# A new order of the opening stage, and gate inputs of the first chunk made in the last half group

## The edit

The first load of samples is split over two DMA queues. The warming transposes are 26 instead of 14. The step size (`dtrow`, `dtsum`) comes ahead of the first group's even and odd parts; each half's square root and arctangent is a call of its own, placed among the Newton half steps; eight of these instead of nine stand ahead of the first half group. The second half of the second group's transposes moves into the first half group, and its spectra come two pieces later there. The gate banks are 3 and 1 (r, z) and 4 and 5 (c). The scan uses one bank for both parities of chunk, its states are held twice, and its input is one product instead of two. Banks, seeds and inputs of r and z of the first chunk are made in the last half group. The first step leaves out the products of the zero state's high part.

```diff
-WARM = 14
-EARLY = 9
+WARM = 26
+EARLY = 8
+GATE_BANKS = 3, 1, 4, 5
+BITS_AT, SEEDS_AT, INPUTS_AT = 3, (3, 4), 5
+SPECTRA_LATE = 2
...
-        ps_s = [bank(0, 128, CT // 2), bank(3, 128, CT // 2)]
+        ps_s = bank(0, 128, 2 * CT).rearrange("p (q k b) -> p q k b", q=2, k=CH)
...
-            load(0)
+            sp.dma_start(x_sb[0:64, 0, :], x[0:NB // 2, 0:CP, :]).then_inc(x_in[0], 16)
...
+            act.dma_start(x_sb[64:128, 0, :], x[NB // 2:NB, 0:CP, :]).then_inc(x_in[0], 16)
             act.dma_start(dtrow[:], log_dt.rearrange("(a d) -> a d", a=1)).then_inc(dt_in, 16)
...
                 abs_im(0, h)
+                if h == 0:
+                    magnitude(0, 0)
             newton(0)
-
-            magnitude(0)
+            magnitude(0, 1)
             newton(1)
             load_table(1, ACT.Arctan)
             newton(2)
...
-            for i in range(3, EARLY):
-                newton(i)
+            newton(3)
+            arctangent(0, 0)
             copy_patches(1, 0)
-            arctangent(0)
+            newton(4)
+            arctangent(0, 1)
             load_table(2, ACT.Gelu)
+            newton(5)
...
-            copy_patches(1, 1)
+            for i in range(6, EARLY):
+                newton(i)
...
-            even_odd(dve, v, 0)
-            for h in range(2):
-                copy_patches(0, h)
-
             dve.wait_ge(su_act, 1)
             v.tensor_scalar(dtrow[:], dtrow[:], 1e-4, 1.0, ALU.max, ALU.min).then_inc(su_dve, 1)
             dve.wait_ge(su_dve, 1)
             v.reduce_sum(dtsum[:], dtrow[:], AX).then_inc(su_dve, 1)
+            even_odd(dve, v, 0)
+            for h in range(2):
+                copy_patches(0, h)
...
             add_rows(NG - 1)
-            stack_transition()
...
+            pe.wait_ge(su_dve, 11)
+            pe.wait_ge(bf_ident, 4)
+            pe.wait_ge(im_read, 1)
+            newton(0)
...
+            def ssm_input(c):
+                mm(ps_s[:, c % 2].rearrange("p k b -> p (k b)"), BbarT[:].rearrange("p c n -> p (c n)"),
+                   xlnT[:, c * CT:(c + 1) * CT], start=True, stop=False, skip_group_check=True)
...
+            def set_bits(b):
+                mm(bank(b), ident_bf[:], w_first[:, 0].rearrange("p k h -> p (k h)"), start=True,
+                   stop=True).then_inc(bits_set, 1)
...
+                    if n == 0 and m == 0:
+                        transposes(1, 1)
+                    if n == 0 and m in (SPECTRA_LATE, SPECTRA_LATE + 2):
+                        spectra(g, (m - SPECTRA_LATE) // 2)
...
+                    if n == NG - 1 and m == BITS_AT:
+                        pe.wait_ge(wp_done[0], 4)
+                        pe.wait_ge(ast_done, 5)
+                        for b in GATE_BANKS[0:2]:
+                            set_bits(b)
+                    if n == NG - 1 and m == INPUTS_AT:
+                        for i in range(2 * KH):
+                            gate_inputs(0, i)
...
-                    recur_hi(c, j, 0, h_hi[:, :, 1])
+                    if not start_of_all:
+                        recur_hi(c, j, 0, h_hi[:, :, 1])
...
-                    if scan_3 and j == CH - 3:
-                        ssm_input(c + 3, 0)
-                    if scan_2 and j == CH - 2:
+                    if scan_3 and j == CH - 2:
+                        pe.wait_ge(s_done, CH * (c + 3))
+                        ssm_input(c + 3)
+                    if scan_2 and j == CH - 1:
                         ssm_out(c + 2, False)
```

More of the change, by code:

```diff
@@ L172, in audio_tower @@
         BbarT = sb("BbarT", [DM, NCOPY, N])
-        states = sb("states", [128, CT])
+        states = sb("states", [128, 2, CT])
         s_stack = sb("s_stack", [128, NB], F16)
@@ L227, in audio_tower @@
         ps_out, ps_row = bank(6), bank(7)
-        ps_rz = [ps[:, 4 + g, :].rearrange("p (q m t b) -> p q m t b", q=2, m=KH, t=CH) for g in range(2)]
-        ps_c = [bank(b, 128, KH * CT).rearrange("p (m t b) -> p m t b", m=KH, t=CH) for b in (6, 1)]
+        ps_rz = [bank(b).rearrange("p (q m t b) -> p q m t b", q=2, m=KH, t=CH) for b in GATE_BANKS[0:2]]
+        ps_c = [bank(b, 128, KH * CT).rearrange("p (m t b) -> p m t b", m=KH, t=CH) for b in GATE_BANKS[2:4]]
         def gate_columns(g, c):
             return ps_c[c % 2] if g == 2 else ps_rz[g][:, c % 2]
-        ps_s = [bank(0, 128, CT // 2), bank(3, 128, CT // 2)]
+        ps_s = bank(0, 128, 2 * CT).rearrange("p (q k b) -> p q k b", q=2, k=CH)
         ps_a = bank(1, 128, 128)
@@ L243, in audio_tower @@
         dft_in = sem("dft_in")
-        parts_done = sem("parts_done")
+        parts_done = [sem(f"parts_done{g}") for g in range(NP)]
         w1_in = sem("w1_in")
@@ L371, in blocked @@
                 return True
-            if n in (0, 2, 4) and (m, slot) == (SQRT_PIECE + 2, 0):
+            if n in (2, 4) and (m, slot) == (SQRT_PIECE + 2, 0):
+                return True
+            if (n, m, slot) == (1, 1, 0):
                 return True
@@ L392, in newton_bank @@
             at = [key[0] for key, j in SLOTS.items() if j == i]
-            b = 2 if at and (at[0] % 2) else 7
+            b = 3 if i < EARLY else 2 if at[0] % 2 else 7
             return bank(b, 128, N), bank(b, 128, 2 * N)
@@ L419, in even_odd @@
             xs = x_sb[:, g, :].rearrange("p (s n) -> p s n", s=NS)
-            eng.wait_ge(x_in[g], 16)
+            eng.wait_ge(x_in[g], 16 if g else 32)
             ops.tensor_copy(even[:, g, :, 0:KP + 1:KP], xs[:, :, 0:KP + 1:KP])
@@ L423, in even_odd @@
             return ops.tensor_tensor(odd[:, g], xs[:, :, 1:KP], xs[:, :, 2 * KP - 1:KP:-1],
-                                     ALU.subtract).then_inc(parts_done, 1)
+                                     ALU.subtract).then_inc(parts_done[g], 1)
         def scan(v, dst):
@@ L481, in _ @@
             pool.memset(expo_ln[:], -0.5).then_inc(consts, 1)
-            for z in (Xn[:], DY[:], step_w[:], AbarT[:].rearrange("p c n -> p (c n)"), states[:]):
+            for z in (Xn[:], DY[:], step_w[:], AbarT[:].rearrange("p c n -> p (c n)"),
+                      states[:].rearrange("p q t -> p (q t)")):
                 pool.memset(z, 0.0).then_inc(consts, 1)
@@ L564, in _ @@
             fold(0)
-            pool.wait_ge(parts_done, 2)
+            pool.wait_ge(ang_done, 1)
             even_odd(pool, pool, 2)
@@ L619, in abs_im, with magnitude, arctangent @@
                 a.activation(half_of(absim[:, g, :], h), half_of(imag[:, g, :], h), ACT.Abs).then_inc(absim_done, 1)
-            def magnitude(g):
-                for h in range(2):
[L623 to L630, removed]
+            def magnitude(g, h):
+                act.wait_ge(power_done, 2 * g + h + 1)
+                a.activation(half_of(tile(magT, g), h), half_of(power, h), ACT.Sqrt).then_inc(mag_done, 1)
+            def arctangent(g, h):
+                v = half_of(absim[:, g, :], h)
+                act.wait_ge(tang_done, 2 * g + h + 1)
+                a.activation(v, v, ACT.Arctan).then_inc(atan_done, 1)
             def load_table(i, f):
@@ L668, in _ @@
             a.activation(bo_bc[:], bank(2)[:, 2 * DM:3 * DM], ACT.Copy).then_inc(su_act, 1)
[L669 to L670 removed]
+            newton(3)
+            arctangent(0, 0)
             copy_patches(1, 0)
[L672 removed]
+            newton(4)
+            arctangent(0, 1)
             load_table(2, ACT.Gelu)
+            newton(5)
             act.wait_ge(bias_psum, 1)
             a.activation(biasT[:], bank(4)[:, 0:32], ACT.Copy).then_inc(su_act, 1)
[L676 removed]
+            for i in range(6, EARLY):
+                newton(i)
             def ssm_tanh(c, k):
                 act.wait_ge(s_psum, CH * c + k + 1)
[L680 to L681 removed]
+                a.activation(states[:, c % 2, k * NB:(k + 1) * NB], ps_s[:, c % 2, k, :],
                              ACT.Tanh, scale=1.0 / S_SCALE).then_inc(s_done, 1)
@@ L685, in ssm_high @@
                 act.wait_ge(s_done, CH * c + k + 1)
-                a.activation(s_stack[:], states[:, k * NB:(k + 1) * NB], ACT.Copy,
+                a.activation(s_stack[:], states[:, c % 2, k * NB:(k + 1) * NB], ACT.Copy,
                              scale=H_SCALE).then_inc(shi_done, 1)
@@ L731, in _ @@
                     serial(n, m, 0)
+                    serial(n, m, 1)
                     act.wait_ge(hid_psum, p + 1)
@@ L736, in _ @@
                         copy_x2T(0)
-                    serial(n, m, 1)
+                    if n == NG - 1 and m in SEEDS_AT:
+                        act.wait_ge(bits_set, 2)
+                        for i in range(KH):
+                            seed_gate(0, KH * (m - SEEDS_AT[0]) + i)
                     serial(n, m, 2)
@@ L740, in _ @@
                         copy_xT(n - 1)
+                    if n == 0 and m == 0:
+                        copy_patches(1, 1)
                     if n % 2 == 0 and g < NP:
-                        if m == 1:
+                        late = SPECTRA_LATE if n == 0 else 0
```

(127 more changed lines are left out.)

1 line of the change is left out of this document (removed).

## The program it belongs to

```python
# tokenizer: 8 x 64 x 1000 samples, patches of 200
fr = jnp.fft.rfft(x.reshape(B, C, S, 200), axis=-1)
feats = jnp.concatenate([jnp.abs(fr), jnp.angle(fr)], axis=-1)      # 101 + 101
h = gelu(feats @ W1 + b1) @ W2 + b2                                 # 202 -> 808 -> 128, 320 tokens
# state space: 32 states
inv_term = jnp.linalg.inv(I - 0.5 * dt * A)
A_bar, B_bar = (I + 0.5 * dt * A) @ inv_term, dt * (inv_term @ B)
state = tanh(state @ A_bar.T + ub_t)                                # 320 steps
h = h + (states @ C.T + ln(h) * D) @ W_out.T + b_out
# gated recurrence: 256 wide, 320 steps
z = sigmoid(xz_t + hs @ Wwz.T + bwz); r = sigmoid(xr_t + hs @ Wwr.T + bwr)
c = tanh(xc_t + hs * r @ Ww.T + bw);  hs = z * hs + (1 - z) * c
out = h + sigmoid(hs_all @ Wo.T + bo)
```

## Where the time went without the edit

| | before |
|---|---|
| time, median of 3 runs | 918.98 us (913.85 to 919.46) |
| the profiled execution | 915.03 us, span 913.2 us |
| PE busy | 816.4 us, 89% |
| PEld busy | 688.2 us, 75% |
| DVE busy | 578.8 us, 63% |
| ACT busy | 369.7 us, 40% |
| POOL busy | 87.1 us, 10% |
| chain that ended last | PE 82%, ACT 8%, DVE 6%, issue 3% |

### One profiled run, no edit

The page is one execution under the profiler, slowest core; times in us unless marked ns, Lnnn a source line. Parts: engine busy times, 40 slices in busy tenths (PEclk is TensorE's granted clock), DMA queues, the critical chain, the costliest instruction groups (busy, mean ns, idle before and its releaser), DMA issues.

```text
span 913.2 us, 40428 instructions
## 1 busy us (share of the span) xinstructions
PE 816.4 (89%) x17021; PEld 688.2 (75%) x17021; DVE 578.8 (63%) x3478; ACT 369.7 (40%) x2000; POOL 87.1 (10%) x201
## 2 busy tenths in 40 slices
PE   5699999989899999998998998999999989988976
PEld 3476667778788787787887887887887878877765
DVE  3533525436767767667677677677677676776654
ACT  3466766433434334334334334333333343343322
POOL 3203204110000000000000000000000000000000
PEclk9999999985555555555555555555555555555555
DMA  7100000000000000000000000000000000000000
GB/s 155 48 2 1 1 1 1 1 1 3 4 6 7 3 6 6 3 6 3 6 6 4 6 6 4 6 6 3 6 6 3 6 6 4 6 4 6 6 4 8
DMA packets 7452, 8.51 MB, mean 9 GB/s; under 512 B 1343, under 2 KB 6557, under 8 KB 7271
## 3 DMA queue, kind: packets, MB, share of 16 engines
q1 hardware_dynamic: 6965, 5.92, 2.9%
q0 software_dynamic: 256, 0.01, 0.0%
q10 hardware_dynamic: 50, 0.00, 0.0%
HBM read 4.62 MB, written 1.31 MB: 6 GB/s over the span
## 4 chain that ended last, share of the span: by engine, by line
PE 82%; ACT 8%; DVE 6%; issue 3%; DMA 1%; POOL 0%; POOLq 0%; DVEq 0%
PE ps L1367 42%; PE ps L1373 11%; PE ps L1224 8%; PE ps L1281 5%; PE ps L1296 3%; DVE h_hi L427 3%; PE ps L1381 3%; ACT addend L792 2%; PE ps L1194 2%; PE ps L1206 1%; PE ps L1145 1%; PE ps L1213 1%; PE ps L1159 1%; PE ps L1161 1%; DMA x_sb<-in_x 1%
## 5 line engine op out<-in xcount | busy, mean ns | idle before, releaser
L1367 PE MATMUL ps<-h_hi,w_first 128*128 128x8 f16 x2560 | 268.1, 170 | 55.9 <-DVE h_hi L427 55.4
L1367 PEld LDWEIGHTS ps<-h_hi,w_first 128*128 128x128 f16 x2560 | 220.7, 104 | 110.4 <-DVE h_hi L427 110.4
L1367 PE MATMUL ps<-h_hi,w_rest 128*128 128x8 f16 x5120 | 277.5, 168 | 0.0
L1367 PEld LDWEIGHTS ps<-h_hi,w_rest 128*128 128x128 bf16 x5120 | 241.4, 105 | 0.1
L782 ACT ACTIVATE tanh_r<-ps 128x16 f32<-128x16 f32 x320 | 58.6, 183 | 262.3 <-PE ps L1373 262.3
L1373 PE MATMUL ps<-h_lo,w_first 128*128 128x8 f16 x2560 | 160.4, 168 | 0.1
L1367 PE MATMUL ps<-rh_hi,w_first 128*128 128x8 f16 x1280 | 136.9, 173 | 12.1 <-DVE rh_hi L1052 1.0
L1367 PEld LDWEIGHTS ps<-rh_hi,w_first 128*128 128x128 f16 x1280 | 109.9, 104 | 39.1 <-DVE rh_hi L1052 1.1
L1367 PE MATMUL ps<-rh_hi,w_rest 128*128 128x8 f16 x2560 | 139.0, 168 | 0.0
L427 DVE TENSOR_TENSOR_SCAN h_hi<-coef,addend 128x32 f16<-128x32 f32 x320 | 73.2, 229 | 85.0 <-ACT addend L792 85.0
L1367 PEld LDWEIGHTS ps<-rh_hi,w_rest 128*128 128x128 bf16 x2560 | 122.1, 105 | 0.0
(11 more groups left out here) (204 smaller groups left out, 1369.3 us busy)
## 6 DMA issues: line engine op xcount, KB each, us to landing
x_sb<-in_x SPq DMA_DIRECT2D x4, 500.0 KB
out<-res SPq DMA_DIRECT2D x20, 64.0 KB, 2.0
W_sb<-in_L_tok_W SPq DMA_DIRECT2D x1, 606.0 KB
W_sb<-in_L_tok_W SPq DMA_DIRECT2D x1, 384.0 KB
wnat<-in_L_ffn_Wwr SPq DMA_DIRECT2D x1, 256.0 KB, 4.1
wnat<-in_L_ffn_Wwz SPq DMA_DIRECT2D x1, 256.0 KB, 12.2
wnat<-in_L_ffn_Ww SPq DMA_DIRECT2D x1, 256.0 KB, 10.8
wunat<-in_L_ffn_Wur SPq DMA_DIRECT2D x1, 128.0 KB, 7.1
```

What stands on the lines that cost most here:

```text
L1367: mm(gate(c, j, g, m), w[:, m * 128:(m + 1) * 128], state[:, k * NB:(k + 1) * NB], start=False, stop=False, skip_group_check=True)
```

## On the chip

Change in run time: -0.37%.

The changed kernel takes 911.37 us (median of 20 runs, 908.5 to 916.19); the kernel before, in 20 runs with it, takes 914.2 us. The ratio is 0.9963, with a 95% interval of 0.9949 to 0.9978: faster, by 3.4 us at the ratio, about a third of what was forecast. The median of the first three runs of before, which the prediction started from, lay 4.8 us above that of the twenty.

A forecast was written before the change was run, and what follows sets the result against it. The prediction took TensorE to bound the kernel nearly everywhere after its start. From 918.98 us it took 8 us for the opening and 2.5 us for the passage, giving 908.5; it predicted 908 us, range 901 to 915.

The forecast's parts named there:

- the opening: Start to first hidden-layer product: root about 5.35 us earlier, arctangent some 3 us, about 1 us against; net about 8 us.
- the 5.35 for which ScalarE stood idle: Before the first Newton copy at 25.39 us: ScalarE's idle time, by about which the first square root should come back.
- the sum: Whole kernel: 918.98 us less 8 and less 2.5, giving 908.5 us.
- TensorE sets the pace behind the opening: From the first hidden-layer product on: TensorE bounds the chain, so all of the net 8 us should reach the end.
- The passage to the recurrence: Last down product to recurrence: 1.95 us waiting goes, gate work moves to the half group before; worth about 2.5 us.
- The products on a zero state: First step of the recurrence: leaving them out counts within the passage's gain of about 2.5 us, with no separate size.
- The recurrence is unchanged: Recurrence steps, 2.22 us each: half-microsecond pieces fit into the wait for the next state; no gain counted.
- the joined scan input: In the recurrence: should be free, fitting into the wait for the next state.
- the way to a slower kernel that was named: Recurrence: shared scan bank holds up TensorE 0.05 us in 320 steps, 16 us, time 924; slower by over 1%: 0.04.

## Review

### Why the opening's gain didn't reach the end

The main cause: the first load of samples, split by rows over two queues, lands 4.4 us later than the whole load did (VectorE starts on it at 12.28 us instead of 7.88), at the head of the chain that the new order was to shorten. With the load in one transfer again and nothing else undone, the changed kernel takes 904.94 us, a ratio of 0.9893 to the kernel before instead of 0.9963: 6.4 us less. With the split by rows alone put into the kernel before, that one becomes 0.7% slower, 919.4 us. The second cause is a granted clock at half (1.2 GHz) from 59.6 to 73.2 us, in the second half group, where the kernel before has full clock: 3.9 us in the traces.

Point by point:

- **The opening is worth 8 us net, by a square root and arctangents that no longer stand behind Newton steps.** The mechanism is right, and its size was put too low: the first root's input was ready at 18.08 us before, so 7.4 us could come back at the root and not only the 5.35 for which ScalarE stood idle. With the load in one transfer the first square root comes 9.5 us earlier than before (16.01 against 25.49 us) and the first hidden-layer product 11.5 us earlier (28.03 against 39.51). What failed is a term that the sum didn't have: the diff also splits the first load, and no price was put on it. In the changed kernel the first product is 5.9 us ahead (33.57), not 11.5. Why the split is late was tested: cut by samples instead of rows, with the same bytes on the same two queues, the samples are there by 6.74 us. So it is the shape of each transfer and not the second queue. The Trainium skill has a rule for this ("DMA: Bandwidth & Descriptors", section "Why a DMA increments its semaphore by 16 and not by 1"): a transfer runs on the largest number of engines, up to 16, that divides the slowest dimension on both sides, and from these two issuing engines always on the lowest-numbered ones. By it the whole load (8 and 128) has eight engines, each half by rows (4 and 64) four, the same four for both, and each half by samples eight. The three landing times agree with that, and so does the mean busy share of the 16 DMA engines from 2 to 4 us, 0.30 with the halves by rows and 0.45 in the other two; no run here shows the engines one by one.
- **TensorE sets the pace behind the opening, so all of it reaches the end.** This failed as well. The changed kernel is 5.9 us ahead at the first hidden-layer product and 0.04 us ahead at the copy of the third group's transposes at 75 us. The first half group takes no longer than before (22.7 us against 23.2), the second 18.7 us instead of 12.3. TensorE sets the pace there, but for most of the time at half its speed: the clock is 0.50 from 59.6 to 73.2 us, and 1.00 in the kernel before. With spare transposes in TensorE's waits, and the load in one transfer, the clock is 1.00 there and the second half group takes 14.8 us; without them it takes 18.7. So 3.9 us are the clock's; at full clock the chain of that half group goes through ScalarE and VectorE, where the other 2.6 us over the kernel before are to be looked for. The Trainium skill ("TensorE: Matmul & The Clock Gate", section "What's actually happening") holds that half rate is the default and that activity lifts it; the trace agrees in that the clock of the second half group is 1.00 with the spare products and 0.50 for most of it without them. The half clock of the first half group, 0.50 from 8.4 to 39.1 us, isn't a loss against the kernel before. TensorE had done nothing since 6.3 us when it fell, and until 13.66 us it had one product of 0.58 us, because the samples were late. But the kernel before has that half clock too, though its trace gives 1.00: three transposes of its samples take 0.96 us at 9.27, as in the changed kernel at 0.50, against 0.57 us at 1.00 with the load in one transfer, and its hidden-layer products take the time of the half clock until 44.9 us.
- **The passage to the recurrence is worth 2.5 us.** Right in mechanism and sum. From the skip product of the last half group to the first product of the recurrence it is 22.50 us before and 19.86 after, 2.64 less; with the kernel before given the gate work in the last half group, the scan in one bank and the shorter first step, and nothing of the opening, the ratio is 0.9962 (0.9935 to 0.999). Of it, 4.0 us go between the last down product and the recurrence, and 1.4 us come back in the half group that took the work. The products on a zero state, left out, give only 0.2 us (7.02 us instead of 7.25 to the third step's transposes): by the chain those steps wait for VectorE.
- **The recurrence is unchanged, and the joined scan input is free.** Right: from those transposes to the end of the span it is 707.4 us in both (205.77 to 913.2, 203.11 to 910.5). The shared bank holds up nothing, so the way to a slower kernel that was named, 0.05 us in each of 320 steps, didn't come.
- **The sum and the time.** A gain of 10.5 us was worked out, and the ratio gives 3.4. By it the change stays within 1%, which was given a chance of 0.34, and not faster by over 1%, which was given 0.62. That the time, 911.37 us, still lies near the predicted 908 is luck with the base: 918.98 us was the median of three runs, and that of twenty is 914.2. Of the twenty, thirteen lie at 912.8 to 914.4 and seven at 918.1 to 919.5, and two of the first three were among the seven.

Open: what makes the clock fall a second time, and what sets the end of the half clock in the old order. In the changed kernel TensorE had been busy 8.93 of the 10 us from 50 to 60, and waited 1.07 us just ahead of the fall. With the old opening the products come to full speed at 44.9 us in the kernel before, and only between 51.2 and 56.0 us where the passage alone was changed; there the first half group takes 28.4 us (38.83 to 67.25) instead of 23.2. How much of the spread of the kernel before (911 to 919 us over all its runs) this is, wasn't tested. In one set of 24 runs of it, 12 have a mean clock of 0.586 to 0.591, and there the time goes with the clock: 911.0 to 911.4 us at 0.591, 917.0 to 918.1 at 0.586 and 0.587. The other 12 have 0.608 to 0.613, like the trace of the kernel before (0.609) whose clock record doesn't show the half clock that its products had; their median, 915.5 us, is near that of the first 12, 917.1. The changed kernel has 0.581 to 0.589 in all its 20 runs.

### What to carry to other kernels

Price every part of a diff that touches the head of the chain, the loads above all: a transfer cut in two over two queues can land later than one, and which dimension is cut decides it. A gain at one point of the chain is a gain at the end only if the stretch behind it runs at the same speed, so ask what clock TensorE will have there. Check the clock that a profile gives against the length of one and the same product at both levels. And the smaller the difference that is to be seen, the more runs the base needs.

### What was not expected of the hardware

- The same 500 KB over the same two queues: ready by 6.74 us cut by samples, at 12.28 cut by rows; 7.50 in one transfer.
- TensorE at half clock while it is busy all the time: 35 recorded instructions from 60 to 70 us, where there were 59 at full clock; it took from 59.6 until 73.2 us to come back.
- A granted clock of 1.00 in a trace, over products that ran at half: a pair of 384 columns took 1.62 us at 39.51 us in the kernel before, 0.89 us from 44.92.
- Spare transposes in the waits didn't make the kernel slower: 899.03 us at a ratio of 0.9865 (0.983 to 0.9901), against 0.9893 (0.9852 to 0.9934) without them, with 36 of them in waits behind the samples and 16 more ahead of these. That they make the whole kernel faster isn't shown by the times, as the intervals overlap.
